# Gates grouped as batches 0-1 and 2-7, row-strip scores, rank-4 products over 128 rows, slot-major second expert layer

## The chip, the cores and the metric

One Trainium2 chip, one of its cores. Every time is in microseconds of the device, from one execution of the whole program; lower is better. TensorE multiplies matrices (its weight loads are listed apart, as PEld), VectorE (DVE), ScalarE (ACT) and GpSimd (POOL) work on elements, SyncE (SP) issues the DMAs.

## What is computed

Eight batches of 256 tokens with 256 features go through two layers, each with a residual. The first is an mLSTM-like attention with 8 heads of 32 features, whose decay matrix comes from gates:

```
gate_in = concatenate([q, k, v])                       # q = layernorm(x), k = v = ctx
itilde, ftilde = gate_in @ Wi_w.T + Wi_b, gate_in @ Wf_w.T + Wf_b
csum   = cumsum(log_sigmoid(ftilde))
D      = exp(csum[i] - csum[j] + itilde[j] - max_j)    # j <= i
C      = (q_h @ k_h.T) * D / TAU
H      = C @ v_h / (max(|sum_j C|, exp(-max_d)) + 1e-6)
x      = x + groupnorm(H) * gn_w + gn_b
```

The second is a soft mixture of 16 experts with 16 slots each: logits between normalised tokens and `mu`, softmax over tokens (dispatch) and over slots (combine), two expert products with a gelu between them, and the combination back to tokens. All of it is in float32.

## The kernel before

A batch is two tiles of 128 tokens (index c). The program is written out by hand for each engine; each runs its own list strictly in order, and semaphores tie the lists together. There are four stages.

**Start.** SyncE loads x and ctx batch by batch (`load`), then the gate biases (L280). VectorE takes statistics (`stats`, L912), GpSimd the scale (L371, L373), VectorE the norm (`norm`, L920). TensorE transposes q and ctx (`qk_transposes`), ScalarE copies them out (`qk_copy`), TensorE multiplies with the gate weights (`gates`, L625). The weights stand in a zero-filled strip WZ, so that the eight heads of each batch land on rows of their own. Gates are collected in two groups of four batches, each in one PSUM bank. For a group VectorE and ScalarE compute the rows: `gate_rows_a` (bias, -|f|), `softplus`, `gate_rows_b` (two scans along the tokens, L937 to L959), `token_rows`. `rows_transposes` and `token_cols` bring them to token columns TT. VectorE also computes the head means of ctx (`head_means`) and GpSimd subtracts them (`centre`).

**Attention loop, b = 0 to 7.** SyncE copies a batch's rows from MHL and GHL into MROW and GROW (L310, L311). `args(b)` makes the exponents of D: per quarter batch one product that lays down the causal mask (L665) and four products of four rows (L669). ScalarE takes the exponential (`decay`). `scores(b, c, hh)` multiplies k with QZ, a copy of q in which each head's 32 rows stand alone among zeros (L683); SyncE makes these copies (`head_copies`, L286) into QZ, which GpSimd has filled with zeros. A float32 product is two instructions, of TensorE in the trace. `cmul` (L1006) multiplies scores and decay, `pv` (L717) multiplies with the values. The part of the second tile that comes from the first goes through a state: `ev` (GpSimd, L395), `state`, `kv` (L999), `apply`, `ho` (L1014), `h1` (L1021). `post_a`, `head_rs` (GpSimd, L401, L403) and `post_b` are the group norm, `lstats` and `lnorm` the next layer norm. VectorE's order in an iteration is ho(b), cmul(b+1,0), h1(b), post_b(b-1), kv(b+1), cmul(b+1,1), post_a(b), lnorm(b-2), lstats(b-1). TensorE works one batch ahead on arguments and scores.

**Routing.** A pipeline over batches of transposes, logits, softmax both ways and slot inputs.

**Experts.** All 16 first layers (L843, two experts on two column halves of the array in turn), bias and gelu into HSZ (L593), the second layers feature-major (L851: for each pair of experts, all batches), copies out (L598, L1186), then for each batch transposes back (`soT`, L864), the bias (`so`, L1195), the combination (`comb`, L874) and the residual (`yy`, L1205).

## Time and profile before

| | us |
|---|---|
| median of 3 runs (lowest, highest) | 234.95 (234.28, 237.01) |
| profiled execution: its own time | 234.55 |
| profiled execution: first to last instruction (span) | 232.8 |
| busy: TensorE, VectorE, ScalarE, GpSimd | 204.4, 162.8, 92.9, 89.0 |
| mean granted TensorE clock, share of full speed | 0.961 |

The profile is one execution. A row names engine, line of the kernel, operation, output and inputs. Where it says x8, eight instructions are merged; a length is then from the first start to the last end. Ends of matmuls are modelled, so rates are read from starts. The idle time in brackets is of that engine just before the row, with what ended it.

### The profile page before, as it was taken

To read this page: it belongs to the slowest core of one execution; us is meant where nothing else is said; L and a number is where in the kernel's file an instruction comes from. 1 tells how busy PE (TensorE), PEld (TensorE's weight loads), DVE (VectorE), ACT (ScalarE), POOL (GpSimd) and SP (SyncE) were. 2 spreads that over 40 slices of the span, in tenths; PEclk is the share of its full clock that TensorE was granted. 3 is DMA by queue.
4 is the path that set the end of the run, shared out by engine and by line. 5 is a ranking of instruction groups with operands and counts; after the bars stand their busy time and mean duration, and the time that the engine had idled before them with its cause. 6 is when DMAs were issued, how large, how long until landed. Compare 5 with 4: busy or idle time off the path is not lost.

```text
span 232.8 us, 3458 instructions
## 1 busy us (share of the span) xinstructions
PE 204.4 (88%) x1139; PEld 154.4 (66%) x1139; DVE 162.8 (70%) x393; ACT 92.9 (40%) x227; POOL 89.0 (38%) x118
## 2 busy tenths in 40 slices
PE   0479996698999999999999999886989997896993
PEld 0356663454777777767777778665879885785882
DVE  2699898613235495999998998999996582225673
ACT  2244395621134323223242424597578662621000
POOL 7689873301004327090656564747351000000000
PEclk9999999558999999999999999999799999999999
DMA  4994898000102020202020000100000000000334
GB/s 143 289 338 97 86 195 174 10 0 22 32 0 52 0 54 1 51 1 52 1 48 3 3 0 24 25 0 1 0 3 0 0 0 3 0 0 4 116 109 135
DMA packets 16609, 12.07 MB, mean 52 GB/s; under 512 B 6072, under 2 KB 16576, under 8 KB 16592
## 3 DMA queue, kind: packets, MB, share of 16 engines
q1 hardware_dynamic: 16592, 11.86, 20.4%
q8 instruction: 9, 0.15, 0.3%
q14 instruction: 8, 0.07, 0.1%
HBM read 7.39 MB, written 2.10 MB: 41 GB/s over the span
## 4 chain that ended last, share of the span: by engine, by line
PE 56%; DVE 25%; POOL 6%; issue 4%; DMA 3%; SPq 3%; ACT 2%; DVEq 0%; POOLq 0%
PE PS L683 11%; PE PS L717 10%; PE PS L669 8%; PE PS L874 6%; PE PS L786 4%; PE PS L665 4%; PE PS L851 3%; PE PS L742 2%; DMA X<-in_x 2%; DVE Q L920 2%; POOL VE L331 2%; DVE VM L906 1%; PE PS L864 1%; DVE NRM L1057 1%; DVE VM L903 1%
## 5 line engine op out<-in xcount | busy, mean ns | idle before, releaser
L683 PE MATMUL PS<-QZ,QKT 128*128 128x512 f32 x64 | 36.9, 669 | 0.0
L669 PEld LDWEIGHTS PS<-MROW,GROW 4*128 4x128 f32 x128 | 18.2, 201 | 13.0 <-issue 13.0
L665 PE MATMUL PS<-late,identr 128*128 128x512 f32 x32 | 21.1, 658 | 4.0 <-DMA GROW<-GHL 4.0
L403 POOL TENSOR_TENSOR SM<-SM,neghalf 128x16 f32<-128x16 f32 x8 | 23.9, 2992 | 0.7
L669 PE MATMUL PS<-MROW,GROW 4*128 4x128 f32 x128 | 22.8, 301 | 0.0
L487 ACT ACTIVATE C<-PS 128x512 f32<-128x512 f32 x16 | 9.5, 596 | 33.1 <-PE PS L669 33.1
L487 ACT ACTIVATE D<-PS 128x512 f32<-128x512 f32 x16 | 9.6, 597 | 24.5 <-PE PS L669 24.5
L401 POOL TENSOR_SCALAR SM<-SM 128x16 f32<-128x16 f32 x8 | 2.3, 288 | 44.3 <-DVE SM L1047 44.3
L717 PE MATMUL PS<-VE,D 128*128 128x33 f32 x128 | 17.2, 279 | 0.8 <-DVE D L1006 0.8
L717 PE MATMUL PS<-VE,C 128*128 128x33 f32 x128 | 16.8, 278 | 0.2 <-DVE C L1006 0.2
L717 PEld LDWEIGHTS PS<-VE,D 128*128 128x128 f32 x128 | 15.5, 191 | 2.0 <-DVE D L1006 1.0
L717 PEld LDWEIGHTS PS<-VE,C 128*128 128x128 f32 x128 | 15.3, 191 | 1.3 <-DVE C L1006 0.4
L874 PE MATMUL PS<-QKT,VE 128*128 128x256 f32 x64 | 15.1, 381 | 0.3 <-DVE QKT L1195 0.3
L625 PE MATMUL PS<-QKT,WZ 128*64 128x256 f32 x64 | 15.4, 386 | 0.0
L742 PE MATMUL PS<-MU,QKT 128*128 128x256 f32 x64 | 15.2, 381 | 0.1
L447 ACT COPY QKT<-PS 128x512 f32<-128x512 f32 x16 | 8.8, 587 | 16.4 <-PE PS L615 16.3
L742 PEld LDWEIGHTS PS<-MU,QKT 128*128 128x128 f32 x64 | 11.8, 190 | 1.8 <-issue 0.3
L874 PEld LDWEIGHTS PS<-QKT,VE 128*128 128x128 f32 x64 | 11.6, 190 | 1.9 <-DVE QKT L1195 0.6
L683 PEld LDWEIGHTS PS<-QZ,QKT 128*128 128x128 f32 x64 | 10.8, 206 | 2.9 <-issue 2.8
L395 POOL TENSOR_TENSOR EK<-C,TT 128x256 f32<-128x256 f32 x8 | 5.5, 692 | 18.4 <-PE PS L694 13.3
L786 PE MATMUL PS<-QKT 128*128 128x256 f32 x48 | 12.5, 407 | 0.0
L625 PEld LDWEIGHTS PS<-QKT,WZ 128*64 128x64 f32 x64 | 8.2, 138 | 5.6 <-issue 1.7
(157 smaller groups left out, 456.5 us busy)
## 6 DMA issues: line engine op xcount, KB each, us to landing
X<-in_x SPq DMA_DIRECT2D x8, 256.0 KB, 5.3
C<-in_ctx SPq DMA_DIRECT2D x16, 128.0 KB, 4.4
QZ<-QKT SPq DMA_DIRECT2D x32, 64.0 KB, 2.0
W<-in_L_ffn_w SPq DMA_DIRECT2D x4, 512.0 KB, 8.4
out<-QKT SPq DMA_DIRECT2D x8, 256.0 KB, 2.1
MU<-in_L_ffn_mu SPq DMA_DIRECT2D x1, 256.0 KB, 4.2
MROW<-MHL SPq DMA_DIRECT2D x16, 8.0 KB
GROW<-GHL SPq DMA_DIRECT2D x16, 8.0 KB
```

What stands on the lines that cost most here:

```text
L403: pool.tensor_tensor(SM[:, u, 8], SM[:, u, 7], neghalf[:], ALU.pow).then_inc(gn_rs, 1)
L447: act.copy(QKT[:, t].rearrange("p k n -> p (k n)"), PS[:, t % 2, :]).then_inc(qk_sb, 1)
L487: act.activation(DEC[b % 2][:, c, 4 * half:4 * half + 4, :], PS[:, 4 + k % 2, :].rearrange("p (h i) -> p h i", h=4), ACT.Exp).then_inc(dec ...
L625: mm = pe.matmul(PS[0:2 * GH, 2 + g, 0:SEQ], WZ[:, k, w:w + 2 * GH], QKT[:, NC * b:NC * b + NC, k, :], start=(b % GB == 0 and k == 0), sto ...
L665: pe.matmul(PS[:, 4 + k % 2, :].rearrange("p (j i) -> p j i", j=4), identr[:], late[:].unsqueeze(1).to_broadcast([P, 4, P]), start=True, s ...
L669: mm = pe.matmul(PS[:, 4 + k % 2, j * P:(j + 1) * P], GROW[RB * (b % 2):RB * (b % 2) + 4, h, c * P:(c + 1) * P], MROW[RB * (b % 2):RB * (b ...
L683: pe.matmul(PS[:, 2 * c + hh, :], QKT[:, NC * b + c, DC + hh, :], QZ[:, b % 2, :, c, hh, :], start=True, stop=True).then_inc(s_ps, 1)
L717: mm = pe.matmul(PS[:, 6, h * V1:(h + 1) * V1], DEC[b % 2][:, c, h, :], VE[:, NC * b + c, h, :], start=True, stop=True)
L742: mm = pe.matmul(PS[:, 1, c * ES:(c + 1) * ES], XNT[:, b % 2, k, c * P:(c + 1) * P], MU[:, k], start=(k == 0), stop=(k == DC - 1))
L786: mm = pe.matmul(PS[:, 5, k * ES:(k + 1) * ES], xnb(b)[:, c, k * P:(k + 1) * P], ED[:, b % 2, c], start=(c == 0), stop=(c == NC - 1))
L851: mm = pe.matmul(PS[:, (2 + 4 * k + p // 2) % 8, (p % 2) * 2 * P:(p % 2 + 1) * 2 * P], W2[:, p, k * P:(k + 1) * P], HSZ[:, p].rearrange("p ...
L874: mm = pe.matmul(PS[:, 4 + b % 2, c * D:(c + 1) * D], ECT[:, b, k, c * P:(c + 1) * P], SO[:, b % 2, k], start=(k == 0), stop=(k == EC - 1))
```

## The change

**Gates.** The groups are batches 0-1 and 2-7, with the forget gates at row 64 in both (stationary operand of 80 and 112 columns instead of 64). Gates of batches 0 and 1 follow the transposes of these two batches; those of batch 7 stand between the first two argument groups and the first scores. VectorE's order is written out anew: the first group's row chain stands between the norms of batches 5 and 6, the head means of batches 2 to 4 behind the last norm and those of 5 to 7 behind kv(0); the second group's row chain stands in the loop behind h1(0), its token_cols behind h1(1). Twelve bias copies instead of eight stand ahead of load(3); mu's load follows load(3). The square root and reciprocal for mu become a logarithm and an exponential on ScalarE.

**Rows and scores.** MROW and GROW have 128 rows and two buffers side by side; rows 4 to 127 are zero in GROW and MROW, and the rank-4 products read all 128. GpSimd fills them (one part on VectorE). QZ, its fills and the head copies are gone: each head's score is a product of its own 32 rows, head r of four on row strip r into bank r. One (b, c) uses banks 0 to 3, so scores(t) waits for cmul(t-1). TensorE works half a batch ahead instead of one.

**Experts.** HSZ is kept by batch. For each batch and pair of experts the stationary operand is 32 slot columns of HSZ and the moving one W2 (256 columns); pair j writes column strip j. The output is slot-major as `comb` needs it, so the copies out and the transposes back are gone.

TensorE, from the gates of the last batches to the first state product. PS is the PSUM, QKT the transposed q and ctx, and HB in the second piece is the memory in which WZ now lies. Before:

```order
L615 MATMUL PS<-ident,C 128x128 x2
L625 MATMUL PS<-QKT,WZ 64x256 x8
L795 MATMUL PS<-ident,ROWS 128x32 x4
L665 MATMUL PS<-late,identr 128x512
L669 MATMUL PS<-MROW,GROW 128x128 x4
L665 MATMUL PS<-late,identr 128x512
L669 MATMUL PS<-MROW,GROW 128x128 x4
L665 MATMUL PS<-late,identr 128x512
L669 MATMUL PS<-MROW,GROW 128x128 x4
L665 MATMUL PS<-late,identr 128x512
L669 MATMUL PS<-MROW,GROW 128x128 x4
L683 MATMUL PS<-QZ,QKT 128x512 x4
```

And now:

```order
L610 MATMUL PS<-ident,C 128x128 x2
L622 MATMUL PS<-QKT,HB 112x256 x4
L797 MATMUL PS<-ident,ROWS 128x16 x4
L663 MATMUL PS<-late,identr 128x512
L667 MATMUL PS<-MROW,GROW 128x128 x4
L663 MATMUL PS<-late,identr 128x512
L667 MATMUL PS<-MROW,GROW 128x128 x4
L622 MATMUL PS<-QKT,HB 112x256 x4
L682 MATMUL PS<-QKT 128x128 x8
L695 MATMUL PS<-VE,EK 128x132 x2
L663 MATMUL PS<-late,identr 128x512
L667 MATMUL PS<-MROW,GROW 128x128 x4
```

The gates of the last batch moved behind the first two argument groups (L663, L667), and the eight row-strip score products (L682) stand where four wide ones did, for half a batch.

GpSimd, from the scale of batch 1 (LV, RS) on; the names in brackets are semaphores. Before:

```order
L371 TENSOR_SCALAR LV<-MV 128x2 [waits ln_mv]
L373 TENSOR_TENSOR RS<-LV,neghalf 128x2 [waits ln_var]
L380 MEMSET QZ 128x2048
L331 TENSOR_TENSOR VE<-C,VM 128x8x32 [waits v_mean]
L331 TENSOR_TENSOR VE<-C,VM 128x8x32
L371 TENSOR_SCALAR LV<-MV 128x2 [waits ln_mv]
L373 TENSOR_TENSOR RS<-LV,neghalf 128x2 [waits ln_var]
L331 TENSOR_TENSOR VE<-C,VM 128x8x32 [waits v_mean]
L331 TENSOR_TENSOR VE<-C,VM 128x8x32
L371 TENSOR_SCALAR LV<-MV 128x2 [waits ln_mv]
L373 TENSOR_TENSOR RS<-LV,neghalf 128x2 [waits ln_var]
L382 MEMSET GROW 36x2048
```

And now:

```order
L362 TENSOR_SCALAR LV<-MV 128x2 [waits ln_mv]
L364 TENSOR_TENSOR RS<-LV,neghalf 128x2 [waits ln_var]
L366 MEMSET MROW 128x2048
L362 TENSOR_SCALAR LV<-MV 128x2 [waits ln_mv]
L364 TENSOR_TENSOR RS<-LV,neghalf 128x2 [waits ln_var]
L368 MEMSET GROW 128x2048
L371 MEMSET MROW 4x4096 [waits mrow_zero,rows_zero]
L372 MEMSET GROW 4x2048
L362 TENSOR_SCALAR LV<-MV 128x2 [waits ln_mv]
L364 TENSOR_TENSOR RS<-LV,neghalf 128x2 [waits ln_var]
L320 TENSOR_TENSOR VE<-C,VM 128x8x32 [waits v_mean]
L320 TENSOR_TENSOR VE<-C,VM 128x8x32
```

The subtractions of head means (VE) left these steps, and after the scale of batch 2 three fills stand ahead of the scale of batch 3.

TensorE, second expert layer and the first combination. Before:

```order
L851 MATMUL PS<-QZ,W 128x256 x16
L864 MATMUL PS<-ident,QKT 128x128 x8
L874 MATMUL PS<-QKT,VE 128x256 x4
L864 MATMUL PS<-ident,QKT 128x128 x4
L874 MATMUL PS<-QKT,VE 128x256 x4
L864 MATMUL PS<-ident,QKT 128x128 x4
L874 MATMUL PS<-QKT,VE 128x256 x4
```

And now:

```order
L856 MATMUL PS<-W,X 32x256 x16
L868 MATMUL PS<-QKT,VE 128x256 x4
L856 MATMUL PS<-W,X 32x256 x8
L868 MATMUL PS<-QKT,VE 128x256 x4
L856 MATMUL PS<-W,X 32x256 x8
L868 MATMUL PS<-QKT,VE 128x256 x4
L856 MATMUL PS<-W,X 32x256 x8
```

The 16 wide products and the transposes became eight products of 32 weight columns per batch, two batches of them ahead of the first combination (L868).

```diff
...
-    GB = NB // 2
-    GH = GB * H
+    GB0 = (0, 2)
+    GBN = (2, NB - 2)
+    GH = H * GBN[1]
+    GR = (H * GBN[0], GH)
+    FO = 64
...
-        MROW = sb("MROW", [RB + 4, H, SEQ], F32R)
-        GROW = sb("GROW", [RB + 4, H, SEQ], F32R)
+        MROW = sb("MROW", [P, 2, H, SEQ], F32R)
+        GROW = sb("GROW", [P, 2, H, SEQ], F32R)
...
+        HSZ = X[:, 2 * NC:6 * NC].rearrange("p t d -> p (t d)").rearrange("p (b e m) -> p b e m", b=NB, e=EP)
...
+            load(1)
...
-            load(1)
+            load(2)
...
+            for s in range(GBN[1]):
+                for g, v in ((0, Wi_b), (1, Wf_b)):
+                    sp.dma_start(BG[g * FO + H * s:g * FO + H * s + H, 0:1], v.unsqueeze(1)).then_inc(bias_in, 16)
+            load(3)
...
-            for b in range(2, NB):
+            for b in range(4, NB):
                 load(b)
-            for g, v in ((0, Wi_b), (1, Wf_b)):
-                for b in range(GB):
-                    sp.dma_start(BG[g * GH + H * b:g * GH + H * b + H, 0:1], v.unsqueeze(1)).then_inc(bias_in, 16)
-            def head_copies(b):
...
-            sp.wait_ge(qz_zero, 2)
...
             sp.dma_start(GNW[:], bc(gn_w)).then_inc(vec_in, 16)
...
-            sp.wait_ge(rows_one, 2)
+            sp.wait_ge(rows_one, 4)
             for b in range(NB):
...
-                    sp.wait_ge(split, 4 * (b // GB + 1))
...
+                g = 0 if b < GB0[1] else 1
+                if b == GB0[g]:
+                    sp.wait_ge(split, 4 * (g + 1))
+                hb = slice(H * (b - GB0[g]), H * (b - GB0[g]) + H)
                 if b >= 2:
                     sp.wait_ge(arg_ps, 4 * (b - 1))
...
                 for a in range(2):
...
+                    sp.dma_start(MROW[2 + a:3 + a, b % 2].bitcast(F32), MHL[hb, g, a, :].bitcast(F32)).then_inc(rows_in[b % 2], 16)
+                    sp.dma_start(GROW[a:a + 1, b % 2].bitcast(F32), GHL[hb, g, a, :].bitcast(F32)).then_inc(rows_in[b % 2], 16)
+            sp.wait_ge(x1_sb, NB - 1)
             for k in range(EC):
...
-            pool.memset(MROW[:].bitcast(F32), 1.0).then_inc(rows_one, 1)
+            pool.memset(GROW[:, 0].bitcast(F32), 0.0).then_inc(rows_zero, 1)
+            pool.wait_ge(rows_zero, 1)
+            pool.memset(GROW[0:4, 0].bitcast(F32), 1.0).then_inc(rows_one, 1)
             for b in range(NB):
...
-                    pool.memset(QZ[:, 0], 0.0).then_inc(qz_zero, 1)
+                if b == 1:
+                    pool.memset(MROW[:, 1].bitcast(F32), 0.0).then_inc(rows_zero, 1)
+                if b == 2:
+                    pool.memset(GROW[:, 1].bitcast(F32), 0.0).then_inc(rows_zero, 1)
+                    pool.wait_ge(rows_zero, 3)
+                    pool.wait_ge(mrow_zero, 1)
+                    pool.memset(MROW[0:4].bitcast(F32), 1.0).then_inc(rows_one, 2)
+                    pool.memset(GROW[0:4, 1].bitcast(F32), 1.0).then_inc(rows_one, 1)
+                if b == 3:
+                    centre(0)
+                if b == 4:
                     pool.wait_ge(mu_in, 16)
...
-                if b == 1:
-                    pool.memset(QZ[:, 1], 0.0).then_inc(qz_zero, 1)
-                if b == 3:
-                    pool.memset(GROW[:].bitcast(F32), 1.0).then_inc(rows_one, 1)
+                    centre(1)
                 if b == 5:
                     masks()
-                if b >= 1:
-                    centre(b - 1)
-            centre(NB - 1)
...
                 if b >= 2:
...
+            for b in range(2, 5):
+                centre(b)
             ev(0)
...
+            for b in range(5, NB):
+                centre(b)
...
-            for t in range(4, 12):
+            for t in range(6):
                 qk_copy(t)
             softplus(0)
-            for t in range(12, NT):
+            for t in range(6, 10):
                 qk_copy(t)
             token_rows(0)
+            for t in range(10, NT):
+                qk_copy(t)
...
+            decay(0, 0, 4)
             softplus(1)
-            decay(0, 0, 4)
+            act.wait_ge(mu_max, 1)
+            act.activation(MUN[:], MUN[:], ACT.Ln).then_inc(mu_ln, 1)
+            act.wait_ge(mu_ln, 1)
+            act.activation(MUN[:], MUN[:], ACT.Exp, scale=-0.5).then_inc(mu_rs, 1)
             for b in range(NB):
+                if b == 1:
+                    token_rows(1)
                 if b + 1 < NB:
...
-                if b == 1:
-                    token_rows(1)
                 if b + 1 < NB:
...
             qk_transposes(3)
-            pe.wait_ge(musq, 1)
-            pe.wait_ge(b1_sb, 1)
-            for k in range(DC):
...
             pe.wait_ge(wt_step, 3)
+            gates(0)
+            gates(1)
             for b in range(2, NB):
-                gates(b - 2)
                 qk_transposes(NC * b)
                 qk_transposes(NC * b + 1)
-            gates(NB - 2)
-            gates(NB - 1)
+                if b >= 3:
+                    gates(b - 1)
+                if b == 5:
+                    pe.wait_ge(musq, 1)
+                    for k in range(DC):
+                        mm = pe.matmul(PS[:, 4, 0:ES], ones[:], MUQ[:, k], start=(k == 0), stop=(k == DC - 1))
...
+                        pe.wait_ge(mu_max, 1)
                     pe.matmul(PS[:, 4 + k % 2, :].rearrange("p (j i) -> p j i", j=4), identr[:],
...
                         h = 4 * half + j
...
+                        mm = pe.matmul(PS[:, 4 + k % 2, j * P:(j + 1) * P], GROW[:, b % 2, h, c * P:(c + 1) * P],
+                                       MROW[:, b % 2, h, c * P:(c + 1) * P], start=False, stop=(j == 3))
                     mm.then_inc(arg_ps, 1)
-            def scores(b, c, hh):
...
-                if b == 0 and hh == 0:
+            def scores(b, c):
+                t = NC * b + c
+                if t == 0:
                     pe.wait_ge(qk_sb, NT)
...
-                pe.matmul(PS[:, 2 * c + hh, :], QKT[:, NC * b + c, DC + hh, :],
-                          QZ[:, b % 2, :, c, hh, :], start=True, stop=True).then_inc(s_ps, 1)
+                    pe.wait_ge(row_step, 9)
+                else:
+                    pe.wait_ge(c_sb, t)
+                for hh in range(DC):
+                    for r in range(HPC):
+                        rows = slice(HD * r, HD * r + HD)
+                        mm = pe.matmul(PS[:, r, hh * P:(hh + 1) * P], QKT[rows, t, DC + hh, :],
...
+                mm.then_inc(s_ps, 1)
...
+                if b == 0:
                     pe.wait_ge(ve_ones, 1)
...
             rows_transposes(0)
-            args(0, 0, 4)
-            scores(0, 0, 0)
-            scores(0, 0, 1)
-            scores(0, 1, 0)
-            scores(0, 1, 1)
+            args(0, 0, 2)
+            gates(NB - 1)
+            scores(0, 0)
             state(0)
             for b in range(NB):
...
                 for c in range(NC):
-                    for half in range(2):
-                        if more:
-                            args(b + 1, 2 * c + half, 2 * c + half + 1)
-                        if b == 2 and c == 1 and half == 1:
-                            rows_transposes(1)
-                        pv(b, c, half)
-                        if more:
-                            scores(b + 1, c, half)
+                    nb, n = divmod(NC * b + c + 1, NC)
+                    if nb < NB:
+                        args(nb, 2 * n, 2 * n + 2)
+                        scores(nb, n)
+                    pv(b, c, 0)
+                    if b == 1 and c == 1:
+                        rows_transposes(1)
+                    pv(b, c, 1)
                     if c == 0:
-                        if not more:
-                            p_xnT(0)
                         apply(b)
-                if more:
+                if b + 1 < NB:
                     state(b + 1)
+            p_xnT(0)
...
-            for k in range(DC):
-                for p in range(EP):
...
-                    mm = pe.matmul(PS[:, (2 + 4 * k + p // 2) % 8, (p % 2) * 2 * P:(p % 2 + 1) * 2 * P],
-                                   W2[:, p, k * P:(k + 1) * P], HSZ[:, p].rearrange("p q n -> p (q n)"),
...
-            pe.wait_ge(soa_sb, 4)
-            pe.wait_ge(sov_sb, 4)
-            def soT(b):
+            def slot_out(b):
+                if b == 0:
...
                 if b >= 2:
...
                 for k in range(EC):
-                    for c in range(DC):
-                        tr = pe.transpose(PS[:, 2 + b % 2, k * D + c * P:k * D + (c + 1) * P],
-                                          SOT[:, c, b, k * EPC:(k + 1) * EPC, :].rearrange("p e s -> p (e s)"), ident[:])
-                tr.then_inc(soT_ps, 1)
+                    for j in range(4):
+                        p = 4 * k + j
+                        if b == 0 and j == 0:
+                            pe.wait_ge(hid_sb, 2 * k + 2)
+                        mm = pe.matmul(PS[32 * j:32 * j + 32, 2 + b % 2, k * D:(k + 1) * D], HSZ[:, b, p, :], W2[:, p, :],
...
+                mm.then_inc(so_ps, 1)
...
+                if b == 0:
...
                 if b >= 2:
...
+            dve.memset(WZ, 0.0).then_inc(wz_zero, 1)
...
+            dve.memset(MROW[:, 0].bitcast(F32), 0.0).then_inc(mrow_zero, 1)
             stats(0)
             stats(1)
-            for b in range(NB):
-                norm(b)
...
-                    weights()
-                if b + 2 < NB:
-                    stats(b + 2)
+            norm(0)
+            weights()
+            norm(1)
+            stats(2)
+            stats(3)
+            norm(2)
+            head_means(0)
+            norm(3)
+            stats(4)
+            gate_rows_a(0)
+            head_means(1)
+            norm(4)
+            stats(5)
+            norm(5)
+            gate_rows_b(0)
+            stats(6)
+            norm(6)
+            stats(7)
+            norm(7)
+            token_cols(0)
...
+            dve.tensor_scalar(MUN[:], PS[:, 4, 0:ES], NORM_FLOOR_SQ, None, ALU.max).then_inc(mu_max, 1)
+            for b in range(2, 5):
                 head_means(b)
...
-                if b == GB + 1:
-                    gate_rows_a(0)
-            gate_rows_b(0)
-            token_cols(0)
-            gate_rows_a(1)
-            gate_rows_b(1)
...
+                dve.wait_ge(s_ps, NC * b + c + 1)
                 dve.wait_ge(dec_sb, 4 * b + 2 * c + 2)
...
+                d = DEC[b % 2][:, c].rearrange("p (r k) i -> p r (k i)", r=HPC)
+                dve.tensor_tensor(d, PS[:, 0:HPC, 0:DC * P], d, ALU.mult).then_inc(c_sb, 1)
...
+            gate_rows_a(1)
             kv(0)
+            for b in range(5, NB):
+                head_means(b)
             cmul(0, 0)
...
                     h1(b)
...
+                if b == 0:
+                    gate_rows_b(1)
+                if b == 1:
                     token_cols(1)
...
```

## Rows read from the trace of the kernel before

**Rows 1.** Busy time of each engine in two stretches: name and length, then each engine, clock, DMA share, GB/s.
```profile
40.00:50.00 10.00, 7.16 (x21) 4.94 (x21) 4.64 (x11) 5.28 (x7) 3.05 (x3) 0.54 0.04 8
117.30:129.20 11.90, 11.90 (x70) 8.58 (x69) 10.94 (x26) 4.25 (x12) 7.41 (x8) 1.00 0.10 25
```

**Rows 2.** VectorE in the loop, in time: start, length, engine, line, operation, tiles, idle before.
```profile
87.58 0.43 DVE L1014 TENSOR_TENSOR HT<-PS,TT 128x264 f32<-128x264 f32 x1
...
125.96 0.43 DVE L1014 TENSOR_TENSOR HT<-PS,TT 128x264 f32<-128x264 f32 x1
...
128.17 0.43 DVE L1021 TENSOR_TENSOR HB<-PS,HT 128x264 f32<-128x264 f32 x1 [0.65 <-PE PS L717]
...
137.91 0.43 DVE L1014 TENSOR_TENSOR HT<-PS,TT 128x264 f32<-128x264 f32 x1
```

**Rows 3.** TensorE in one quarter of a batch, in order of time.
```profile
68.93 0.48 PE L665 MATMUL PS<-late,identr 128*128 128x512 f32 x1
69.34 0.66 PE L669 MATMUL PS<-MROW,GROW 4*128 4x128 f32 x4
69.93 1.08 PE L717 MATMUL PS<-VE,C 128*128 128x33 f32 x8
70.84 1.10 PE L683 MATMUL PS<-QZ,QKT 128*128 128x512 f32 x2
```

**Rows 4.** TensorE in the expert layers, in order of time; the last row is its weight loads.
```profile
199.30 0.44 PE L843 MATMUL PS<-D,W 128*64 128x128 f32 x4
199.52 0.44 PE L843 MATMUL PS<-C,W 128*64 128x128 f32 x4
...
202.49 7.20 PE L851 MATMUL PS<-QZ,W 128*128 128x256 f32 x32 [0.35 <-ACT QZ L593]
...
214.83 1.89 PE L874 MATMUL PS<-QKT,VE 128*128 128x256 f32 x8
...
225.66 3.62 PE L874 MATMUL PS<-QKT,VE 128*128 128x256 f32 x16
...
204.23 5.05 PEld L851 LDWEIGHTS PS<-QZ,W 128*128 128x128 f32 x24 [0.16 <-ACT QZ L593]
```

**Rows 5.** All engines, in order of time: batch 2's statistics, then the first row chain.
```profile
10.21 0.75 DVE L912 BATCH_NORM_STATS2 ST<-X 128x6 f32<-128x256 f32 x2 [1.40 <-DMA X<-in_x]
...
33.83 0.41 DVE L937 SCALAR_TENSOR_TENSOR LS<-GT,JNK 32x256 f32<-32x256 f32 x1
...
38.21 0.41 DVE L959 TENSOR_TENSOR GHL<-G,GHL 32x256 fp32r<-32x256 f32 x1
...
42.84 0.79 PE L665 MATMUL PS<-late,identr 128*128 128x512 f32 x1 [4.01 <-DMA GROW<-GHL]
```

**Rows 6.** Costliest groups: line, operation, tiles, count, total and mean ns, idle before.
```profile
L403 POOL TENSOR_TENSOR SM<-SM,neghalf 128x16 f32<-128x16 f32 x8 | 23.9, 2992 | 0.7
...
L920 DVE TENSOR_SCALAR Q<-X,MV,RS 128x256 f32<-128x256 f32 x16 | 10.3, 683 | 1.0 <-POOL RS L373 0.9
...
L1006 DVE TENSOR_TENSOR C<-PS,C 128x1024 f32<-128x1024 f32 x8 | 9.7, 1215 | 0.0
...
L912 DVE BATCH_NORM_STATS2 ST<-X 128x6 f32<-128x256 f32 x16 | 6.0, 412 | 5.9 <-DMA X<-in_x 5.9
...
L903 DVE TENSOR_REDUCE VM<-C 128x8 f32<-128x256 f32 x16 | 5.7, 400 | 0.0
L373 POOL TENSOR_TENSOR RS<-LV,neghalf 128x2 f32<-128x2 f32 x8 | 5.6, 704 | 0.7
...
L395 POOL TENSOR_TENSOR EK<-C,TT 128x256 f32<-128x256 f32 x8 | 5.5, 692 | 18.4 <-PE PS L694 13.3 <-DVE TT L964 5.1
...
L375 POOL MEMSET QZ<- 128x2048 f32 x1 | 1.8, 1809 | 0.0
```

**Rows 7.** Issues of the SyncE queue, in order of time: the bias copies.
```profile
14.15 1.34 SPq L280 DMA_DIRECT2D BG<-in_L_xattn_Wi_b  x4
```

193 lines of the change are left out of this document (75 added, 118 removed).

## Prediction

> **What bounds the kernel now.** I read the time first by stretches, then the engines' rows inside the attention loop, then the start and the end. In the stretch that covers one batch of the loop, TensorE is busy for all of 11.90 us and VectorE for 10.94 us of it, at the full clock [rows 1]: TensorE sets the pace, and VectorE is close behind. The reader should see that second fact as much as the first. VectorE waits once per batch, 0.65 us before the row at 128.17, for the products of TensorE [rows 2]. So a batch costs 11.95 us (125.96 to 137.91) while TensorE is the bound, and about 11.95 - 0.65 = 11.3 us if TensorE gave its results in time.
>
> A quarter of a batch on TensorE is: mask product 0.41 us, four rank-4 products 0.59 us, eight decay-value products 0.91 us [rows 3], then a score product in two instructions. A 256-column instruction takes 7.20/32 = 0.225 us [rows 4], so the score's two 512-column ones about 0.9 us: 2.8 us per quarter, 11.2 us per batch, and two further small groups make up the rest.
>
> Before the loop the order of events is: row chain of VectorE from 33.83 to 38.62, four row copies by DMA, first mask product at 42.84 [rows 5]. From 40 to 50 us the granted clock is 0.54 on the mean [rows 1], so much of the first batch's arguments and scores runs at 1.2 GHz after the wait for the copies.
>
> **Part 1, row-strip scores and rank-4 products over 128 rows.** Out go the head copies by DMA and the zero-filled QZ; 64 instructions of 512 columns become 256 of 128 columns and 32 rows, 16 for each half batch. Nothing before shows four row strips at once. Bounds for 16 of them: all four strips at once, 16 x 0.111/4 = 0.45 us (0.111 is one of the eight instructions of 128 weight columns, 0.91/8 [rows 3]); none at once and the worst rate of the rank-4 rows, 16 x 0.59/4 = 2.4 us. The nearest row is the first expert layer, where two column strips alternate: four instructions of 128 columns start within 0.22 us (199.30 to 199.52), 0.055 each [rows 4], half of 0.111. The overlap of strips is complete there. I take 0.65 us with the change of array shape on both sides, against 1.8 us before.
>
> The rank-4 products take 0.59 us for four where four full-height ones take 0.45: 0.14 us per quarter lies in going from 128 rows to 4 and back [rows 3]. Reading 128 rows should take that away, 0.6 us per batch (bounds: 0 and 0.6). The array then changes shape only round the scores, four times a batch instead of eight.
>
> The Trainium skill, "TensorEngine Tiling (Array Packing)", Key Properties, states that a change of tiling mode drains TensorE, and that tiles otherwise load and multiply in parallel. The first half agrees with the 0.14 us of [rows 3] and speaks against the new scores; by it alone they would cost about as much shape change as one rank-4 group each, 0.3 us per batch, which TensorE can pay.
>
> Together TensorE's batch falls from 11.9 by 4 x 0.9 - 2 x 0.65 = 2.3 and by 0.6 to about 9 us. But VectorE needs 11.3 us. So of 2.9 us saved only 0.65 per batch is seen: scores stop being the bound, and the loop passes to VectorE.
>
> **Part 2, gates in groups 0-1 and 2-7.** The first group is ready after two batches, but what releases the loop is behind other work, in three queues.
> - GpSimd. Its step for batch 2 now carries three fills, of 2048, 4096 (on four partitions) and 2048 columns. A fill of 2048 columns is 1.81 us [rows 6], so after batch 2's scale they last 4 x 1.81 = 7.2 us. Batch 2's statistics start near 10.2 [rows 5] and end near 11.3, its scale about 0.9 us later (0.70 for the power [rows 6]): 12.2. The fills end at 19.3, and batch 3's scale, on which VectorE's batch 3 waits, comes at 20.3. TensorE runs dry before it.
> - The copies of the bias grow from 8 to 12 (four take 1.34 us [rows 7]) and stand ahead of batch 3's load: 4 us later. The fills cover it.
> - VectorE. Batch 3 is normalised at 21.0 (0.68 for two, with its wait [rows 6]); then statistics (0.83 for two instructions), the first gate rows, one head mean (0.8 plus 0.2), batches 4 and 5, until 27.6. The row chain takes 4.7 us as at 33.83 to 38.62 [rows 5]: until 32.3. Batches 6 and 7 follow strictly one by one, each statistics, GpSimd's scale and norm, 2.8 us: 38. TensorE adds batch 7's transposes (0.9), gates of batch 6 (8 x 0.22), rows: 41.3; then mu's maximum releases the first mask product at 42.3.
> That is 0.5 us before the old 42.84. The early row chain buys almost nothing at this point; the copies by DMA are by then long done.
>
> From there, at full clock, each number is the time at which the step ends. Two argument groups, each 0.41 + 4 x 0.11 us [rows 3]: 44.1; gates of batch 7, 8 x 0.22: 45.9; bias on VectorE, which the scores wait for: 46.5; scores, 0.65 with the signal: 47.3; state, four instructions and GpSimd's ev ahead of it: 48.2. VectorE then takes three head means (3 x 0.9) before the first score product: 51.5. That product (1.22 us [rows 6]), the scores that wait for it and the next product are at 54.7, TensorE's eight value products in two quarters (2 x 0.91 [rows 3]) and apply at 55.7, its arguments and scores of batch 1 at 58.3, VectorE's product 59.6, h1(0) 60.6. Now the second row chain stands in VectorE: 65.4. kv(1) and the product are at 67.1, post_a(0) at 69.0. Batch 2's rows can be copied only after the chain: 4.2 us (38.62 to 42.84 [rows 5]), 69.6; its arguments end at 71.4, its scores at 72.1, h1(1) at 74.7, token_cols(1) at 75.0.
>
> There a new wait stands. GpSimd's queue has ev(2) ahead of head_rs(0), and ev(2) now waits for token_cols(1); post_b(0) on VectorE, right behind token_cols(1), waits for head_rs(0). So 0.69 + 0.2 + 2.99 us [rows 6] pass with VectorE idle: 79.1. Behind it queues what in mid-loop takes from h1 at 128.17 to ho at 137.91, 9.74 us [rows 2], less h1 itself and the lnorm that batch 1 lacks (about 1.4 us), so 8.3: ho(2) is at about 87.4. In the kernel before, ho(2) is the row at 87.58 [rows 2]. Gain to here 0.2 us.
>
> From ho(2) to ho(5) before: 38.4 us (87.58 to 125.96). After: 3 x 11.3 and, for mu's scaling, whose reciprocal is gone, at most the 1.2 us of a product of 1024 columns [rows 6]: 35.1. Gain 3.3. ho(5) to ho(6) and on to the last product: 0.65 and 0.5. Loop and start together: 0.2 + 3.3 + 0.65 + 0.5 = 4.7 us. The expert routing behind it has the same work and the same order on VectorE, which is its bound at first; I cost it at nothing. p_xnT(0) now comes after the last values, at most 1 us later, covered by ScalarE's squares; without that cover it costs 1 us.
>
> **Part 3, slot-major second layer.** Out: 32 instructions of 256 columns (7.20 us), 8 copies out, and 32 transposes. Before, from 202.49 to the end of the last combination at 225.66 + 3.62 = 229.28, with a period of (225.66 - 214.83)/5 = 2.17 us [rows 4]. In: 16 instructions per batch with 32 weight columns each, four column strips. Bounds per batch: 16 x 0.225/4 = 0.9 and 16 x 0.225 = 3.6. I take 0.9 plus 0.15 for the shape, by the strips at 199.30. The second half of batch 0 waits for the second gelu as before (204.23 [rows 4]): slots of batches 0 and 1 end at 205.7, first combination 205.8, period 8 x 0.22 + 1.05 = 2.8: six periods and, since the last two batches have no slot group between them, two combinations of 1.75: 226.1. Gain 3.2.
>
> **Sum.** Against the profiled execution's 234.55 us: 4.7 + 3.2 = 7.9, so 226.6. The median of the runs shown is 234.95, 0.4 above it: 227.0.
>
> **Rivals.**
> *The start opens earlier.* If the fills are cheaper beside other work, or batch 3 does not wait for all of them, the 7.2 us stall and part of the 3.9 us wait go: up to 9 us more, 218. For it: the inputs would be there by then. Against: the four-partition fill has 4096 columns per partition, and the order on GpSimd is strict in every row of the trace.
> *Strips overlap only in part.* Two at a time in column strips: slot groups of 1.8, period 3.7, which is 6.5 us worse. Row strips in turn: 16 x 0.111 = 1.8 us, so TensorE stays the bound at about 11.6 and each early score adds 1.1. Either alone gives 231 to 234. For it: nothing shows four strips. Against: 0.055 at 199.30.
> *Slower: no overlap of column strips.* Place: the tail. Each slot group then takes 3.6 us, the period is 1.75 + 3.75 = 5.5, the tail ends 8 x 2.7 = 21 us later than I forecast, less the overlap with what VectorE does there: 243 to 247. It decides once a slot group takes over 1.05 + 7.9/8 = 2.0 us (0.13 us per instruction). Against it: that same row.
> *The change does not reach the pace at all* (VectorE's idle stays, since waits move): 4.7 becomes 0 and the tail's 3.2 stays: 231.7.
>
> **How the numbers follow.** Forecast (223 to 230) 0.5; earlier start (214 to 223) 0.2; partial overlap or no pace gained (230 to 237) 0.19; slower (238 to 248) 0.11. The range 216 to 237 leaves under 0.2 out. About 1% (2.3 us) is what a measurement of this kernel tells from no change. Below 232.6: 0.5 + 0.2 + 0.06 = 0.76; within 1%: 0.12; above 237.3: 0.12.
>
> **What would show it.** VectorE in mid-loop with no idle before h1 and TensorE idle instead, a period near 11.3; 16 score instructions within 0.7 us; the first mask product near 42; GpSimd's fills until 19; VectorE idle 4 us after token_cols(1); slot groups of 0.9 to 1.1 us and a tail period of 2.8. Wrong would be strips that start 0.1 us apart, a first mask product before 38, or a period of 12.

## The result, and the profile after

The changed kernel takes 268.09 us (median of 4 runs, 264.18 to 270.37) against 234.81 us for the kernel before beside it (4 runs, 234.28 to 237.01). The ratio is 1.131, with a 95% interval of 1.113 to 1.149; this ratio, like all below, compares only runs within 1.5% of the fastest of their kernel, and two of the changed kernel's four, the profiled one among them, lie above that. Forecast were 227.0 us and a range of 216 to 237. The profiled execution took 268.29 us; its page has these lines, the engines' busy time, then the 40 slices of TensorE's busy share and of its granted clock:

```profile
span 266.6 us, 3928 instructions
PE 232.5 (87%) x1395; PEld 200.9 (75%) x1395; DVE 164.7 (62%) x390; ACT 87.2 (33%) x222; POOL 91.2 (34%) x120
...
PE   0868967399997999999999999997876999879994
...
PEclk9995999855555555555555555556999999999999
```

The row to read is the last one. From the ninth slice to the twenty-seventh the granted clock is 0.5, 1.2 GHz. The kernel before had 2.4 in nearly all of the loop; the same row of its page:

```profile
PEclk9999999558999999999999999999799999999999
```

The view by windows puts the whole attention loop into it, and one batch of mid-loop inside it:

```profile
51.40:184.50 133.10, 129.01 (x714) 120.17 (x715) 76.40 (x178) 31.75 (x70) 46.53 (x50) 0.50 0.01 3
```
```profile
101.56:117.99 16.43, 16.43 (x93) 15.36 (x94) 10.60 (x27) 3.18 (x6) 5.87 (x5) 0.50 0.01 3
```

A batch takes 16.43 us, 11.90 in [rows 1]. TensorE (first sum) is busy for all of it, at half clock; VectorE (third) for 10.60, hardly another amount than before. The chain of waits of the same stretch is TensorE alone (start, length, what):

```profile
103.73 0.53 PE PS L663
104.27 0.75 PE PS L667 x4
105.01 1.17 PE PS L682 x16
106.18 3.55 PE PS L718 x16
109.73 1.04 PE PS L704 x4
```

Sixteen value products (L718) take 3.55 us where two quarters of [rows 3] took 1.82, four rank-4 products 0.75 where 0.59 stood although they read all rows now. Each step is what was planned, at half the speed.

Where the 33.7 us between the two profiled executions arise, by the start of the row ho (of batches 2 and 7): before 87.58 and 144.23 us, after 97.02 and 176.52. So 9.4 us come before ho(2), 22.9 in five batches, and 1.4 behind ho(7). There, 62.1 us pass to the second layer's first product where 58.3 did; the half clock reaches 8 us into this stretch (to 184.5 us) and is the likely reason. It eats the tail's gain. On VectorE, ahead of ho(2), the wait that I had forecast stands at its place, late (start, length, group, and in brackets the idle time before it):

```profile
83.44 0.43 DVE L1025 TENSOR_TENSOR HB<-PS,HT 128x264 f32<-128x264 f32 x1 [3.02 <-PE PS L718]
83.79 0.35 DVE L961 COPY TT<-PS 128x192 f32<-128x192 f32 x1
88.15 1.24 DVE L1058 TENSOR_TENSOR SM<-SM 128x16 f32<-128x16 f32 x1 [4.01 <-POOL SM L396]
```

The tail, as a chain of waits: a slot group of 1.00 us and a combination of 1.92, a period of 2.93, where 1.05 and 2.8 were forecast.

```profile
240.29 1.50 PE PS L856 x24
241.79 1.95 PE PS L868 x8
243.73 1.00 PE PS L856 x16
244.74 1.92 PE PS L868 x8
...
258.36 1.00 PE PS L856 x16
259.36 3.67 PE PS L868 x16
```

### The profile page after: what moved, and what is told of

Read it like the earlier page. It is cut to its first block, busy times and chain, and to the rows that moved or that the text cites. A ratio compares the mean times of both kernels' runs of the same rounds, so it can differ in the third digit from the quotient of the medians.

```text
span 266.6 us, 3928 instructions
## 1 busy us (share of the span) xinstructions
PE 232.5 (87%) x1395; PEld 200.9 (75%) x1395; DVE 164.7 (62%) x390; ACT 87.2 (33%) x222; POOL 91.2 (34%) x120
## 4 chain that ended last, share of the span: by engine, by line
PE 69%; DVE 17%; POOL 5%; issue 2%; ACT 2%; ACTq 0%; DVEq 0%
PE PS L718 21%; PE PS L667 8%; PE PS L682 7%; PE PS L868 6%; PE PS L663 5%; PE PS L787 3%; PE PS L704 3%; PE PS L695 3%; PE PS L743 3%; PE PS L856 3%; DVE VM L897 2%; PE PS L841 1%; DVE Q L914 1%; POOL MROW L371 1%; PE PS L622 1%
## 5 line engine op out<-in xcount | busy, mean ns | idle before, releaser
L667 PEld LDWEIGHTS PS<-MROW,GROW 128*128 128x128 f32 x128 | 33.0, 315 | 2.9
L718 PEld LDWEIGHTS PS<-VE,C 128*128 128x128 f32 x128 | 28.0, 330 | 1.7 <-issue 1.6
L718 PEld LDWEIGHTS PS<-VE,D 128*128 128x128 f32 x128 | 27.9, 330 | 1.8 <-issue 1.8
L718 PE MATMUL PS<-VE,C 128*128 128x33 f32 x128 | 29.0, 402 | 0.0
L718 PE MATMUL PS<-VE,D 128*128 128x33 f32 x128 | 29.0, 403 | 0.0
L667 PE MATMUL PS<-MROW,GROW 128*128 128x128 f32 x128 | 28.8, 372 | 0.0
L663 PE MATMUL PS<-late,identr 128*128 128x512 f32 x32 | 23.1, 721 | 0.7 <-DVE MUN L994 0.7
L682 PE MATMUL PS<-QKT 32*128 32x128 f32 x256 | 19.3, 446 | 4.5 <-DVE D L1011 3.8
L682 PEld LDWEIGHTS PS<-QKT 32*128 32x128 f32 x256 | 14.7, 310 | 6.6 <-DVE D L1011 3.9
L622 PE MATMUL PS<-QKT,HB 128*112 128x256 f32 (+1 forms) x64 | 17.7, 429 | 0.0
L868 PE MATMUL PS<-QKT,VE 128*128 128x256 f32 x64 | 15.7, 390 | 0.0
L868 PEld LDWEIGHTS PS<-QKT,VE 128*128 128x128 f32 x64 | 11.6, 189 | 4.2 <-issue 2.5
L622 PEld LDWEIGHTS PS<-QKT,HB 128*112 128x112 f32 (+1 forms) x64 | 12.1, 196 | 3.2 <-issue 0.7
```

Source lines behind the costliest of these rows:

```text
L622: mm = pe.matmul(PS[0:n, 2 + g, 0:SEQ], WZ[:, k, w:w + n], QKT[:, NC * b:NC * b + NC, k, :], start=(s == 0 and k == 0), stop=(s == GBN[g] ...
L663: pe.matmul(PS[:, 4 + k % 2, :].rearrange("p (j i) -> p j i", j=4), identr[:], late[:].unsqueeze(1).to_broadcast([P, 4, P]), start=True, s ...
L667: mm = pe.matmul(PS[:, 4 + k % 2, j * P:(j + 1) * P], GROW[:, b % 2, h, c * P:(c + 1) * P], MROW[:, b % 2, h, c * P:(c + 1) * P], start=Fa ...
L682: mm = pe.matmul(PS[:, r, hh * P:(hh + 1) * P], QKT[rows, t, DC + hh, :], QKT[rows, t, hh, :], start=True, stop=True)
L718: mm = pe.matmul(PS[:, 6, h * V1:(h + 1) * V1], DEC[b % 2][:, c, DC * (h % HPC) + h // HPC, :], VE[:, NC * b + c, h, :], start=True, stop= ...
L868: mm = pe.matmul(PS[:, 4 + b % 2, c * D:(c + 1) * D], ECT[:, b, k, c * P:(c + 1) * P], SO[:, b % 2, k], start=(k == 0), stop=(k == EC - 1))
```

## The experiments

Two theories to begin with. C: TensorE's work in the loop has become too thin once the wide scores are gone, so the granted clock stays at half. W: the waits which the regrouped gates bring at the loop's start cost the clock.

### One part alone (e1, e2)

e1 is the kernel before with the score groups of the change (and its order, half a batch ahead), without head copies and QZ:

```
-                pe.matmul(PS[:, 2 * c + hh, :], QKT[:, NC * b + c, DC + hh, :],
-                          QZ[:, b % 2, :, c, hh, :], start=True, stop=True).then_inc(s_ps, 1)
+                for hh in range(DC):
+                    for r in range(HPC):
+                        rows = slice(HD * r, HD * r + HD)
+                        mm = pe.matmul(PS[:, r, hh * P:(hh + 1) * P], QKT[rows, t, DC + hh, :],
+                                       QKT[rows, t, hh, :], start=True, stop=True)
+                mm.then_inc(s_ps, 1)
```

> The kernel before with the row-strip scores alone, issued half a batch ahead as they are in the change; gates in two groups of four batches, rank-4 products over 4 rows and the expert-major second layer stay. Theory C (clock): the short score products take the place of the only wide products of the loop, the granted clock stays at half through the loop, and TensorE, bound at 1.2 GHz, needs about 16.4 us a batch or more where 11.95 were: 7 x 4.5 = 31 us more, 258 to 272 us. Rival W (the waits that the regrouped gates bring at the loop's start are what costs the clock): here they are absent, so the loop stays at the full clock with VectorE as its bound, 11.3 us a batch, 229 to 233 us.

Measured: 276.38 us, ratio 1.180 (1.176 to 1.183). Its window over the loop:

```profile
40.60:190.70 150.10, 147.33 (x758) 126.16 (x759) 78.86 (x178) 33.51 (x73) 44.38 (x46) 0.50 0.02 4
```

The score groups alone, with the old gates, are enough for the whole loss (their order alone isn't: e4 and e10, below, keep it and lose little or nothing). Rival W falls as the sole cause. The time lies 4 us above C's range; e1 keeps the rank-4 products over 4 rows, which e7 prices below at 11.4 us.

e2 takes only the slot-major second layer (slot_out for the expert-major products, copies and transposes).

> The kernel before with the slot-major second expert layer alone. The loop is untouched. Theory C: the tail plays no part in the loss and gives what the two traces show for it, 26.8 - 24.4 = 2.4 us: 232 to 233 us. Rival T (the tail is what is slower too, or its 32-column products let the clock fall before the end): over 235 us, with a granted clock under 1 in the last 30 us.

Measured: 232.37 us, ratio 0.992 (0.990 to 0.995), a slot group of 1.00 us as in the change. Part 3 works, 1.7 us of the 3.2 forecast.

### Work added to the changed kernel (e3 to e6, e11)

In the score groups, ahead of the first score product, go products whose results nobody reads (i up to 8, t == 0 only, in e3; up to 2 in e4; e11 has e4's only for t < 6):

```
+                for i in range(2):
+                    pe.matmul(PS[:, i % HPC, DC * P:2 * DC * P], QKT[:, t, 0, :], QKT[:, t, 1:3, :],
+                              start=True, stop=True)
```

> The changed kernel, with eight products of 256 columns over all 128 rows added once, ahead of the first scores: as many columns as the first batch's four wide score products had, into columns of the score banks that nobody reads (about 3.6 us of TensorE's time at the full clock, 7.2 at half). Theory C1 (the clock is lifted by a stretch of wide products and then holds in the loop by itself): full clock through the loop, period 11.3 us, 268 - 7 x 5 + 4 = 232 to 238 us. Rival C2 (wide products lift it, but the loop with short scores cannot hold it): clock 1.0 for a short stretch near 52 us and half again soon after, 266 to 273 us. Rival W (not TensorE's products but waits set it): no full clock at all, 272 to 276 us.

> The changed kernel, with two products of 256 columns over 128 rows added ahead of each of the 16 score groups, into columns that nobody reads: half the columns that the wide scores had. They add 0.9 us of TensorE's time per half batch at the full clock and 1.8 at half. Theory C: the granted clock comes back within the first batches and holds, TensorE's batch is 9 + 1.8 = 10.8 us, VectorE bounds the loop at 11.3 to 11.6 us, and more work makes it faster: 230 to 242 us. Rival W: the clock stays at half and the added work costs 7 x 3.6 = 25 us: 290 to 296 us.

e3: 272.37 us, ratio 1.162 (1.158 to 1.166). The clock is at half from about 56 us, where it was from 51.4 in the changed kernel, and stays there (C2); a burst at the start only delays the fall. e4: 242.16 us, ratio 1.035 (1.029 to 1.041), at the upper end of C's range, and W falls. More work, 26 us faster than the changed kernel:

```profile
60.00:80.00 20.00, 17.10 (x118) 15.07 (x118) 9.60 (x23) 5.15 (x11) 0.00 (x0) 0.76 0.02 4
80.00:100.00 20.00, 18.52 (x141) 15.72 (x140) 12.03 (x25) 3.67 (x8) 8.73 (x8) 0.78 0.01 3
100.00:120.00 20.00, 19.43 (x185) 16.97 (x184) 19.38 (x44) 6.36 (x12) 9.80 (x10) 1.00 0.02 5
```

The clock (third column from the right) is mixed in batches 0 to 2 and full in the steady ones. The ho rows are then 10.7 us apart, where I had forecast 11.3 with VectorE as the bound. VectorE is busy 19.38 of 20 us, but TensorE 19.43: with its added products both are at their limit. This shows the cause, since nothing was changed but what TensorE multiplies.

What property of the added work counts? e5 gives it as row strips, e6 as short products:

```
+                for i in range(2 * HPC):                                   # e5
+                    q = slice(HD * (i % HPC), HD * (i % HPC) + HD)
+                    pe.matmul(PS[:, i % HPC, DC * P:2 * DC * P], QKT[q, t, 0, :], QKT[q, t, 1:3, :], start=True, stop=True)
+                for i in range(4):                                         # e6
+                    pe.matmul(PS[:, i, DC * P:(DC + 1) * P], QKT[:, t, 0, :], QKT[:, t, 1, :], start=True, stop=True)
```

> As e4 (242.16 us), but the added products are eight of 256 columns over 32 rows each, four strips at once, so that they take as long as e4's two over 128 rows (two rounds of 0.45 us at the full clock) and sweep the same number of array cells. Theory H (only the occupied share of the array and of the time counts): the clock returns as in e4, 238 to 246 us. Rival R (products in row strips don't lift the clock, however long): half clock through the loop as in the changed kernel, plus 1.8 us per half batch: 290 to 297 us. Rival N (only the length of one product counts, 256 columns and more): as H here; e6 tells it from H.

> As e4 (242.16 us), but the added columns come as four products of 128 columns over all 128 rows per score group where e4 has two of 256. Same columns and rows in total, about 0.9 us at the full clock. Theory H (the sum of columns counts): as e4, 238 to 246 us. Rival N (wide single products are needed, since a short one spends its time on its weights): the clock stays at half, 290 to 297 us.

e5: 240.44 us, ratio 1.022 (1.015 to 1.028). e6: 240.65 us, ratio 1.026 (1.018 to 1.034). Each has the full clock in the steady loop; e5's window:

```profile
92.00:149.00 57.00, 56.31 (x648) 52.61 (x648) 54.29 (x130) 18.98 (x43) 32.35 (x33) 1.00 0.02 4
```

So neither the strips nor a short product are to blame as a form (R and N fall). Weight loads fill 52.61 of the 57.00 us (second sum) and the clock is full; in the changed kernel they fill 15.36 of 16.43 us and it is at half. So neither that share nor the busy share tells the clock. The added products of e4, e5 and e6 bring the clock back alike, whatever their form; which of the things that they have in common does it, these runs don't separate.

> e4 with its added products only ahead of the first six score groups (batches 0 to 2), none in the steady loop. Theory C2 (the loop with thin products can't hold the full clock): the clock that e4 had from 92 us on falls back within a batch or two after the last added product and stays at half; five batches at 16.4 instead of 10.7 us: 262 to 272 us. Rival C1 (once lifted it holds, since TensorE is busy 9 of 11.3 us): 238 to 243 us.

e11: 268.66 us, ratio 1.144 (1.139 to 1.149). The last added product ends at 93.2 us. The clock is full from about 94 us, and the loop without added products loses it within a batch:

```profile
94.00:100.80 6.80, 6.41 (x74) 5.97 (x66) 6.56 (x20) 1.46 (x3) 2.51 (x2) 1.00 0.02 6
101.00:107.00 6.00, 6.00 (x38) 5.46 (x37) 5.74 (x9) 1.71 (x3) 3.78 (x4) 0.50 0.01 3
```

TensorE was busy 6.41 of 6.80 us at the full clock, its one wait was 0.39 us long, and the clock fell all the same. C2 holds. In the changed kernel it falls, at 51.4 us, inside a wait of 3.81 us for the first product of scores and decay; e11 shows a fall without such a wait, so that the waits only choose the moment.

```profile
53.24 1.24 PE L682 MATMUL PS<-QKT 32*128 32x128 f32 x16 [3.81 <-DVE D L1011]
```

### Rank-4 products, gates (e7, e8, e12, e9)

e7 is the changed kernel with GROW[0:4] and MROW[0:4] in the rank-4 products.

> The changed kernel with its rank-4 products read over 4 rows again; scores in row strips stay. Theory C (the scores alone cost the clock): half clock in the loop as in the changed kernel and 0.2 to 0.3 us per quarter more for the change of shape, 270 to 278 us. Rival Z (products over rows that are mostly zero keep the clock down): the full clock comes back in the loop, 228 to 236 us.

Measured: 279.54 us, ratio 1.189 (1.183 to 1.195), 1.5 us above C's range; Z falls. Mask product and four rank-4 products take 0.72 + 1.04 us, 0.53 + 0.75 in the change, both at half clock. Reading 128 rows saves 11.4 us there and is innocent.

e8 is the change without Part 1: wide scores, QZ and its head copies, 4-row products, the old order of quarters. e12 only moves one zero fill:

```
                 if b == 2:
+                    pool.memset(QZ[:, 1], 0.0).then_inc(qz_zero, 1)
                     pool.memset(GROW[:].bitcast(F32), 1.0).then_inc(rows_one, 1)
-                if b == 5:
-                    pool.memset(QZ[:, 1], 0.0).then_inc(qz_zero, 1)
```

> The change without its part on scores and rank-4 products: wide score products with their head copies, rank-4 over 4 rows, quarter-batch order as before; gates in groups 0-1 and 2-7 and the slot-major second layer stay. Theory C (all of the loss is the scores'): the clock is as in the kernel before, the loop 11.95 us a batch, the tail gives 1.7 us as in e2, and the gates between -2 and +2: 229 to 235 us. Rival W (the waits that the regrouped gates bring at the start cost the clock as well): the granted clock is at half for much more than before's 13.7 us after the first mask product, 240 us or more.

> e8 with the zero fills of the wide scores' buffer at GpSimd's batches 1 and 2, so that the head copies and the loads behind them on SyncE's queue leave before the row copies (in e8 the mask products waited 15.3 us for them). Theory C: with this wait gone the wide scores keep the clock up as in the kernel before: 232 to 240 us. Rival W (the regrouped gates leave TensorE waits in batches 0 to 2 in which the clock falls, wide products or not): half clock in over 30 us of the loop, 242 to 265 us.

e8: 277.41 us, ratio 1.165 (1.156 to 1.173), with TensorE idle 15.3 us for the row copies. e12: 274.09 us, ratio 1.166 (1.162 to 1.171); that idle is 10.3 us. Theory C, as I had it, missed by 34 us, and W holds in its mechanism, though 274 us is 9 above its range: against e2 (232.37 us) the regrouped gates, with the moves and orders that come with them, cost 42 us with wide scores in place. By ho(2) it is 33.5 us (120.27 against 86.75). Two windows of e12 say how:

```profile
61.10:102.00 40.90, 33.36 (x100) 23.26 (x100) 12.26 (x27) 5.97 (x12) 3.81 (x5) 0.50 0.04 9
...
115.70:139.50 23.80, 23.80 (x73) 16.82 (x73) 15.18 (x42) 3.40 (x6) 11.46 (x10) 0.50 0.05 13
```

In the first, TensorE stands idle 7.5 of 40.9 us. In the second it is busy all the time, with the very products of the kernel before, and still at half: at half clock a batch takes 19.0 us (ho at 120.27 and 139.26 us). The full clock is back from 139.5 us. Less is multiplied per us at half clock than in the same loop at full clock, and that may be why it takes so long; no run separates it.

> The change with the gates in two groups of four batches as before: scores in row strips, rank-4 products over 128 rows and the slot-major second layer stay (the zero fills are spread over GpSimd's first four batches). Theory C (thin products set the clock, the gates have no part in it): half clock from the first mask product to the end of the loop, e1's 276.4 less what e7 against the changed kernel shows for 128 rows (279.5 - 268.1 = 11.4) less e2's 1.7: about 263 us, 258 to 270. Rival W (the regrouped gates' waits are needed for the loss): full clock, 226 to 233 us.

e9 (the change with the old gates, zero fills spread over GpSimd's batches 0 to 3) gave 270.75, 270.77, 268.36 and 257.83 us; W falls. Its profile, of the first of these, has 0.50 from 50.6 to 187.0 us. With thin scores the gates add nothing to see: the clock is lost already.

### The kernel before with one stall (e13)

```
             def h1(b):
+                if b == 2:
+                    for i in range(7):
+                        dve.tensor_reduce(JNK[:, i:i + 1], CX[0][:, 0:4].rearrange("p b d -> p (b d)"), AX.X, ALU.max)
```

> The kernel before with one stall: ahead of h1(2), VectorE makes seven reductions of 1024 columns whose results nobody reads, about 1.1 us each, 7.5 us in all; TensorE, whose next values wait for h1, stands still for about 6 of them. Theory S (the clock falls in such a wait and, once at half, comes back only slowly though TensorE is then busy all the time with wide scores, as in e12 from 115.7 to 139.6 us): 7 us for the stall and 3 to 8 us more for a batch or more at half clock: 244 to 252 us, with half clock for over 14 us. Rival P (the loop with wide scores gets its clock back at once): the stall alone, 240 to 243 us.

Measured: 246.62 us against 235.27, ratio 1.046 (1.038 to 1.053): 11.4 us for 7.9 us of reductions on an engine that wasn't the bound. TensorE itself stood still for 3.8 us of them, to 96.6 us.

```profile
88.00:96.00 8.00, 4.83 (x30) 3.13 (x28) 8.00 (x9) 0.60 (x1) 1.87 (x2) 1.00 0.14 34
97.10:117.40 20.30, 20.30 (x61) 14.05 (x61) 15.18 (x31) 3.11 (x6) 6.38 (x6) 0.50 0.01 2
```

After a stall in which TensorE is busy 4.83 of 8.00 us, half clock follows for 20.3 us in which it never rests. Theory S holds: a wait is paid twice, once as it stands and once in the half clock behind it. That is the second mechanism, which the regrouped gates bring, and wide products don't protect from it.

### Toward a better kernel (e10, e14, e15, e16)

> e9 with two added products of 256 columns over 128 rows ahead of each score group, as in e4 (their results are read by nobody). Theory C: full clock from the loop's first or second batch on, VectorE bounds the loop at 10.7 us a batch as in e4 (120.09 to 130.78 to 141.47 between the ho rows of e5), where the kernel before has 11.95; with the tail's 1.7 that is 234.1 - 5 x 1.25 - 1.7: 225 to 231 us, faster than both kernels. Rival (the half-batch-ahead order of scores and args needs the regrouped gates, or the first batches run long at half clock as in e4, 51 to 92 us): 233 to 242 us.

e10 is e9 with e4's two added products: 232.01 us, ratio 0.987 (0.982 to 0.992), between the theory's range and the rival's. Two stretches at half clock are left in it, behind waits of TensorE for the row copies and for ev; the second is

```profile
101.20:108.00 6.80, 5.44 (x22) 4.45 (x22) 5.18 (x9) 1.71 (x3) 1.34 (x2) 0.50 0.01 4
```

Its chain of waits in one half batch, all at full clock:

```profile
116.44 0.23 PE PS L653
116.67 0.39 PE PS L657 x4
117.06 0.29 PE PS L653
117.35 0.40 PE PS L657 x4
117.75 0.92 PE PS L670 x4
118.66 0.66 PE PS L674 x16
119.32 1.90 PE PS L709 x16
```

Here the sizes of my Part 1 can be read at the clock for which they were made: 16 scores in 0.66 us (0.65 forecast), four rank-4 products in 0.40 (0.44), and, as an estimate, a batch of 2 x (5.31 - 0.92) = 8.8 us without the added products (L670), where I had said about 9. The chain is TensorE's without a gap, 10.6 us a batch: here TensorE, with its added products, sets the pace.

> e10 (232.01 us) with one added product of 256 columns per score group where e10 has two. Theory D (the clock needs an amount of work that lies between none, e9 with 269.6, and e10's two): at half or in and out, 235 to 268 us. Rival E (one is enough, and at half clock TensorE's batch is 1.8 us shorter): 229 to 232 us.

> e10 with three added products per score group. At the full clock TensorE's batch is 9 + 3 x 0.9 = 11.7 us, so that TensorE is the bound again instead of VectorE's 10.7: 7 x 0.9 = 6 us more than e10 if the clock was full all the time in e10, 236 to 239 us. Rival: e10's half clock from 50.0 to 56.8 and 101.2 to 108.0 us goes, up to 3 us each: 230 to 234 us.

e14: 239.31 us, between 234.71 and 246.34 in four runs; in the profiled one (246.34) the clock is half from 50.0 to 77.2 and 108.0 to 131.8 us:

```profile
50.00:77.20 27.20, 27.20 (x140) 23.53 (x140) 9.84 (x17) 6.51 (x11) 1.59 (x2) 0.50 0.01 3
...
108.00:131.80 23.80, 22.56 (x112) 19.96 (x112) 15.06 (x34) 4.27 (x9) 5.29 (x5) 0.50 0.01 2
```

e15: 237.31 us, ratio 1.007 (1.003 to 1.011), in the range forecast for it. But the clock is not full all the time, as that forecast assumed: it is 0.51 from 50 to 57 us and 0.53 from 105 to 112, the two dips of e10 at the same length, so the rival falls. The clock falls in the waits with one, two or three added products alike; their number sets how soon it is back, after 27 and 24 us with one and after about 7 with two or three (with none, in e9, not before the end of the loop). The third product gains nothing there and costs TensorE's time: a half batch is 5.74 us instead of 5.31. Two is the best of the three.

> e4 (242.16 us: the changed kernel, all parts, with two added products per score group) with GpSimd's power for the first head norm ahead of ev(2). In e4 VectorE waits from 84.87 + 0.35 to 89.58 us for it, 4.4 us. Theory G (that wait is on the path): 238 to 239.5 us. Rival: the row copies of batch 2, which leave only after the second row chain (72.8 us), and TensorE's scores behind them end last anyway, so little is gained: 241 to 243 us.

```
-                if b + 1 < NB:
+                if b + 1 < NB and b > 1:
                     ev(b + 1)
                 head_rs(b - 1)
+                if b == 1:
+                    ev(2)
```

e16: 240.04 us, ratio 1.022 (1.017 to 1.026), 2 us less than e4. The wait of 4 us is gone, but the one behind it shows:

```profile
84.60 0.35 DVE L966 COPY TT<-PS 128x192 f32<-128x192 f32 x1
84.86 0.17 DVE L1063 TENSOR_TENSOR SM<-SM 128x16 f32<-128x16 f32 x1
...
92.26 1.22 DVE L1016 TENSOR_TENSOR D<-PS,D 128x1024 f32<-128x1024 f32 x1 [3.02 <-PE PS L687]
```

The time lies between G's range and its rival's. With their clock mostly up, e10 and e4 differ by 10.2 us, and that is what the regrouped gates cost, with the place of the zero fills. At ho(2) it is 11.8 us (98.44 against 86.63), at ho(7) 6.2, and behind the loop, where e4 has another stretch at half clock and e10 has none, 3.2 more. In it are row copies of batch 2 that leave only at 72.8 us, behind the second row chain, GpSimd's order, and stretches at half clock in the waits.

Both e2 (0.992) and e10 (0.987) are faster than both kernels, by about 1%, with intervals that end below 1. e2 is the simpler, and the two are 0.4 us apart, which these runs can't tell from nothing.

## Why the prediction was wrong

- **The step that failed** is "Together TensorE's batch falls from 11.9 ... to about 9 us", read at the full clock, with "From there, at full clock" behind it. I took out 64 instructions of 512 columns and counted only the time that this frees. The clock was a constant of the sum, no rival named it, and so no case went above 248 us. The runs showed 8.8 us at full clock where it is held (e10), and a batch of 16.4 us at half where it isn't. e1 shows that the scores alone make the kernel slower by 42 us; e4 to e6 and e11 show that it is the clock and what moves it. A second step fails by itself, "Gain to here 0.2 us" for the gates: e12, without Part 1, loses as much.
- **VectorE as the new bound**: not shown. Where the clock was kept, VectorE had no wait to speak of, but TensorE, with added products, took 10.6 of the same 10.7 us (e4, e10). They do show that VectorE needs at most 10.7, not 11.3. In the changed kernel itself TensorE stays the bound, busy 16.43 of 16.43 us.
- **All four row strips at once**: right. Sixteen take 0.66 us at full clock and 1.17 at half. The rival of partial overlap is out.
- **128 rows for the rank-4 products**: right in direction and under-sized. At half clock a quarter saves 0.48 us (e7). At the full clock mask product and four rank-4 products take 0.62 to 0.69 us (e10) where [rows 3] has 1.00, a gain of over 0.3 where 0.15 was forecast, as the mask product got shorter too.
- **The start.** The chain of fills came as worked out (the 4096-column fill from 14.10 us, batch 3's scale done at 20.55, forecast 20.3), the first mask product at 42.02, forecast 42.3, and the first product of scores and decay at 51.98 us, forecast 51.5. Rows stand below. From there it was late: h1(0) done at 66.7 instead of 60.6, and the wait for GpSimd ended at 88.15 instead of 79.1, though it has the 4 us that I gave it. The sum priced each new wait at its own length and not the half clock behind it, which e13 shows. With the clock mostly up the gates are 11.8 us behind at ho(2) (e4 against e10), with wide scores 33.5 (e12 against e2).
- **The tail**: 24.4 us from the second layer's first product (238.63 us) to the end of the last combination (263.03) against 26.8 in [rows 4], 2.4 instead of 3.2; alone it gave 1.7 (e2). The period was 2.93, not 2.8. The slower rival's four column strips in turn did not occur.
- **The rival on the slower side** was a wrong one. It named the tail; the loss was in the loop.

```profile
14.10 3.50 POOL L371 MEMSET MROW<- 4x4096 f32 x1
...
19.85 0.70 POOL L364 TENSOR_TENSOR RS<-LV,neghalf 128x2 f32<-128x2 f32 x1
```
```profile
51.98 1.21 DVE L1011 TENSOR_TENSOR D<-PS,D 128x1024 f32<-128x1024 f32 x1
```

What stays open: why e9's fourth run is over 10 us faster than its others, how much of the 10.2 us between e4 and e10 is waits and how much clock, what VectorE's own pace is with the change, and which property of the added products lifts the clock.

## What to carry to other kernels

Before wide products on TensorE are replaced by cheaper ones, ask what holds its clock afterwards: work it out at half clock too, and make "the loop stays at 1.2 GHz" a rival with its own time (here a steady batch of 16.4 us instead of 11.9). A TensorE that the profile calls 100% busy may run at either clock; read the row of the granted clock beside the busy row. Price a new wait of a few us in such a loop as the wait plus the batches at half clock behind it. Time saved on TensorE can be given back in part as more multiplying; here work that nobody reads served.
